# Input stage in seven pieces, fetch steps at the end of each 64, and column numbers read from PSUM, in a two-layer graph kernel

## The diff under test

The change has four parts. The fetch steps become 56 (SyncE) and 60 (ScalarE) of each 64. The input stage loads and normalises x in seven pieces of seven tiles and projects a tile as soon as its piece is normalised; ScalarE instead of VectorE copies the projected tiles out of PSUM; source indices are turned into `gidx` near the end of this loop, and destination indices, edge masks and the other step data are prepared after it. The one-hot matrices of the five layers compare with column numbers held in PSUM rather than in SBUF. TensorE multiplies the identity by itself 56 times before the first tile.

```diff
-OWN_ACT, OWN_SP = 2 * BODY - GROUP, APART - GROUP
+OWN_SP, OWN_ACT = APART - 2 * GROUP, APART - GROUP
...
+    iota_ps = psum[:, BANKS, 0:W]
...
+            load_x(0)
             sp.dma_start(wA[:, :, 0:D], ...).then_inc(w_in, 16)
             sp.dma_start(a_bc, ...).then_inc(a_in, 16)
+            for g in range(1, NB):
+                load_x(g)
...
-            pool.wait_ge(steps_copied, 1)
+            pool.wait_ge(gidx_ready, 1)
             pool.wait_ge(att_sent[0], SENT * (PAIRS + 1))
...
# ScalarE
+            def deviation(g):
+                act.wait_ge(var_ready, g + 1)
+                act.activation(rstd[:, g * U:(g + 1) * U], rstd[:, g * U:(g + 1) * U], ACT.Sqrt).then_inc(std_ready, 1)
+            def save(n):
+                u = n % PAIR
+                if u % U == 0 and n >= PAIR:
+                    act.wait_ge(att_sent[u // U], n // PAIR * SENT)
+                act.wait_ge(proj_ready, n + 3)
+                act.activation(y_slot(u), dps[:, n % 2, 0:PX], ACT.Copy).then_inc(proj_copied, 1)
+            for n in range(NT + 2):
+                if n < NT:
+                    normalise(n)
+                if n >= 2:
+                    save(n - 2)
# VectorE
+            input_statistics(0)
+            scores_columns()
+            layernorm_end(1, 0, U)
+            input_statistics(1)
+            for n in range(NT):
+                g = n // U
+                dve.wait_ge(h_tr, n + 3)
+                dve.wait_ge(proj_ready, n + 1)
+                nc.vector.tensor_copy(tileT[:, n % 2, :, :], tps[:, n % 2, 0:D]...).then_inc(hT_ready, 1)
+                if n % U == 2 and g + 1 < NB:
+                    layernorm_end(g + 2, (g + 1) * U, (g + 2) * U)
+                if n % U == 3 and g + 2 < NB:
+                    input_statistics(g + 2)
...
-            def make_onehot(slot, col):
-                nc.vector.tensor_scalar(onehot[:, slot, :], iota_free[:], loc[:, col], None, ALU.is_equal).then_inc(onehot_ready, 1)
+            def make_onehot(slot, col, columns=iota_ps):
+                nc.vector.tensor_scalar(onehot[:, slot, :], columns, loc[:, col], None, ALU.is_equal).then_inc(onehot_ready, 1)
...
+            nc.vector.tensor_copy(iota_ps, iota_free[:])
# TensorE
+            pe.wait_ge(consts, 1)
+            for _ in range(56):
+                nc.tensor.matmul(agg[:, BANKS - 1, 0:P], ident[:], ident[:], start=True, stop=True)
+            pe.wait_ge(wext_ready, 1)
```

More of the change, by code:

```diff
@@ L179, in program @@
     assert at[0] <= 3 * NODES
+    input_stats = masks.rearrange("p b v e -> p (b v e)")[:, 0:NT * 6].rearrange("p (n k) -> p n k", k=6)
     stats = ybuf[:].rearrange("p u f -> p (u f)")[:, 0:NT * 6].rearrange("p (n k) -> p n k", k=6)
@@ L191, in program @@
     cleared, consts, selectors = S("cleared"), S("consts"), S("selectors")
-    edge_in, src_in, x_in, w_in, a_in = S("edge_in"), S("src_in"), [S("x_in0"), S("x_in1")], S("w_in"), S("a_in")
+    edge_in, src_in, x_in, w_in, a_in = S("edge_in"), S("src_in"), [S(f"x_in{g}") for g in range(NB)], S("w_in"), S("a_in")
+    x_again = [S("x_again0"), S("x_again1")]
+    src_f, srcT, gidx_ready = S("src_f"), S("srcT"), S("gidx_ready")
     dve_step, pool_step = S("dve_step"), S("pool_step")
@@ L308, in _, with load_x @@
         def _(sp):
-            HX = NB // 2 * U
-            sp.dma_start(X[:, 0:HX, :], x[0:HX * P, :].rearrange("(n p) f -> p n f", p=P)).then_inc(x_in[0], 16)
+            def load_x(g):
+                end = min((g + 1) * U, NT - 1)
+                sp.dma_start(X[:, g * U:end, :], x[g * U * P:end * P, :].rearrange("(n p) f -> p n f", p=P)).then_inc(x_in[g], 16)
+            load_x(0)
             sp.dma_start(wA[:, :, 0:D], w_att.rearrange("(c p) f -> p c f", p=P)).then_inc(w_in, 16)
             sp.dma_start(a_bc, a_att.rearrange("h o -> (h o)").partition_broadcast(P)).then_inc(a_in, 16)
+            for g in range(1, NB):
+                load_x(g)
             sp.wait_ge(cleared, 1)
-            for v, chk in ((dst, cur), (src, schk)):
+            sp.dma_start(X[0:LAST, NT - 1, :], x[(NT - 1) * P:N, :]).then_inc(x_in[NB - 1], 16)
+            for v, chk in ((src, schk), (dst, cur)):
                 got = edge_in if v is dst else src_in
@@ L319, in _ @@
                 sp.dma_start(chk[PART:PART + 1, SC - 1, 0:REST], v[(ET - 1) * P:E].rearrange("(p e) -> p e", p=1)).then_inc(got, 16)
-            sp.dma_start(X[:, HX:NT - 1, :], x[HX * P:(NT - 1) * P, :].rearrange("(n p) f -> p n f", p=P)).then_inc(x_in[1], 16)
-            sp.dma_start(X[0:LAST, NT - 1, :], x[(NT - 1) * P:N, :]).then_inc(x_in[1], 16)
             C = P * P
@@ L332, in _ @@
             sp.dma_start(following[PART:PART + 1, SC - 1, 0:REST - 1], dst[(ET - 1) * P + 1:E].rearrange("(p e) -> p e", p=1)).then_inc(edge_in, 16)
-            sp.wait_ge(masks_ready, 1)
-            sp.dma_start(mask_table.rearrange("(c p) x -> p c x", p=P), step_masks.rearrange("p c v e -> p c (v e)")).then_inc(masks_sent, 16)
-            sp.dma_start(any_table.rearrange("(c p) v -> p c v", p=P), step_any).then_inc(masks_sent, 16)
             def send_att(i, count):
@@ L344, in _ @@
             all_tiles(sp, send_att, False)
+            sp.wait_ge(masks_ready, 1)
+            sp.dma_start(mask_table.rearrange("(c p) x -> p c x", p=P), step_masks.rearrange("p c v e -> p c (v e)")).then_inc(masks_sent, 16)
+            sp.dma_start(any_table.rearrange("(c p) v -> p c v", p=P), step_any).then_inc(masks_sent, 16)
             def load_masks(c):
@@ L370, in _ @@
             sp.wait_ge(step_summed, BATCHES[2 * PAIRED + 1][1] + CREDIT)
-            sp.dma_start(X[:, 0:XT, :], x[0:XT * P, :].rearrange("(n p) f -> p n f", p=P)).then_inc(x_in[0], 16)
+            sp.dma_start(X[:, 0:XT, :], x[0:XT * P, :].rearrange("(n p) f -> p n f", p=P)).then_inc(x_again[0], 16)
             sp.wait_ge(step_summed, BATCHES[2 * PAIRED + 2][1] + CREDIT)
-            sp.dma_start(X[:, XT:NT - 1, :], x[XT * P:(NT - 1) * P, :].rearrange("(n p) f -> p n f", p=P)).then_inc(x_in[1], 16)
-            sp.dma_start(X[0:LAST, NT - 1, :], x[(NT - 1) * P:N, :]).then_inc(x_in[1], 16)
+            sp.dma_start(X[:, XT:NT - 1, :], x[XT * P:(NT - 1) * P, :].rearrange("(n p) f -> p n f", p=P)).then_inc(x_again[1], 16)
+            sp.dma_start(X[0:LAST, NT - 1, :], x[(NT - 1) * P:N, :]).then_inc(x_again[1], 16)
             def send_y(k):
@@ L423, in _ @@
                                             bass.IndirectOffsetOnAxis(ap=gidx[:, t + s:t + s + 1], axis=0)).then_inc(att_landed[landing(c)], 16)
-            pool.wait_ge(x_in[0], 32)
+            pool.wait_ge(x_again[0], 16)
             for n in range(NT):
                 if n == HALF * PX // D:
-                    pool.wait_ge(x_in[1], 64)
+                    pool.wait_ge(x_again[1], 32)
                 pool.wait_ge(sums_taken, n + 1)
@@ L450, in _, with normalise @@
         def _(act):
[L453 to L468, removed]
+            def deviation(g):
+                act.wait_ge(var_ready, g + 1)
+                act.activation(rstd[:, g * U:(g + 1) * U], rstd[:, g * U:(g + 1) * U], ACT.Sqrt).then_inc(std_ready, 1)
+            deviation(0)
+            def normalise(n):
+                g = n // U
+                if n % U == 0:
+                    act.wait_ge(norm_ready, g + 1)
+                if n % U == 1 and g + 1 < NB:
+                    deviation(g + 1)
+                act.wait_ge(h_tr, n + 1)
+                act.activation(tileS[:, n % 2, :], X[:, n, :], ACT.Relu, bias=shift[:, n:n + 1], scale=rstd[:, n:n + 1]).then_inc(h_ready, 1)
+            def save(n):
[9 more added lines that the diff above has]
+                    save(n - 2)
             def place_weights(c, at, size):
@@ L502, in _ @@
             act.activation(sqdeg[:], dinv[:], ACT.Sqrt).then_inc(std_ready, 1)
-            act.wait_ge(var_ready, 2)
+            act.wait_ge(var_ready, NB + 1)
             act.activation(rstd[:], rstd[:], ACT.Sqrt).then_inc(std_ready, 1)
-            act.wait_ge(norm_ready, 2)
+            act.wait_ge(norm_ready, NB + 1)
             def second_normalise(i, count):
@@ L577, in _, with layernorm, layernorm_end @@
                 dve.engine_nop().then_inc(sem, 2)
[L580 to L585, removed]
+            def layernorm(stats, n0=0, n1=NT):
                 link(dve.engine_nop())
-                mean, var = meanvar[:, :, 0], meanvar[:, :, 1]
-                link(nc.vector.tensor_tensor(var, stats[:, :, 1], stats[:, :, 4], ALU.subtract))
+                of = slice(n0, n1)
+                mean, var = meanvar[:, of, 0], meanvar[:, of, 1]
+                link(nc.vector.tensor_tensor(var, stats[:, of, 1], stats[:, of, 4], ALU.subtract))
                 link(nc.vector.tensor_tensor(var, var, var, ALU.mult))
                 link(nc.vector.tensor_scalar(var, var, 0.25, EPS, ALU.mult, ALU.add))
-                link(nc.vector.tensor_tensor(mean, stats[:, :, 2], stats[:, :, 5], ALU.add))
```

(106 more changed lines are left out.)

## The program it belongs to

```python
h = relu(layernorm(x))
hh = einsum('nd,hdo->hno', h, W)                 # 4 heads of 64
e = leaky_relu(s1[:, rows] + s2[:, cols], 0.2)   # s1, s2: hh times the halves of a
alpha = exp(e - segment_max(e)) / segment_sum(...)
x = x + relu(segment_sum(alpha * hh[:, cols], rows))
h = relu(layernorm(x))
for k in range(5):
    agg = segment_sum(h[src] * norm, dst)
    h = h @ W0[k].T + agg @ W1[k].T
return x + h
```

## Baseline

| what | value |
|---|---|
| median of three runs | 6632.84 us |
| time of the profiled execution | 6630.58 us, span 6628.5 us |
| PE, DVE, POOL, ACT busy | 78%, 77%, 71%, 13% |
| mean granted TensorE clock | 0.953 of full speed |
| indirect gathers in the five layers | 4025, 952 ns each, 3830.1 us busy |
| one-hot matrices of the layers | 4162, 375 ns each |
| input stage, 80 to 100 us | PE busy 19.58 us, DVE 12.32, ACT 9.45, POOL 0 |
| input stage, 20 to 40 us | PE busy 0, DVE 4.23, DMA share 0.43 |

### One profiled run, no edit

The page is one execution under the profiler, slowest core; times in us unless marked ns, Lnnn a source line. Parts: engine busy times, 40 slices in busy tenths (PEclk is TensorE's granted clock), DMA queues, the critical chain, the costliest instruction groups (busy, mean ns, idle before and its releaser), DMA issues.

```text
span 6628.5 us, 156329 instructions
## 1 busy us (share of the span) xinstructions
PE 5144.1 (78%) x24157; PEld 4086.8 (62%) x24157; DVE 5124.0 (77%) x11928; ACT 833.3 (13%) x3020; POOL 4683.7 (71%) x4941
## 2 busy tenths in 40 slices
PE   4577777658888887888886888886888887777777
PEld 3577766546666665666665666665666665566665
DVE  5677777858888877777786888876888887777777
ACT  1455566410000010000010000000000001000001
POOL 1777777337777776777776777776777777677777
PEclk9789899779999999999998999998999999999999
DMA  3444444233333343333353333344333344333334
GB/s 119 115 120 116 111 117 112 64 114 104 110 109 108 108 138 98 110 109 108 108 144 94 110 109 109 108 132 143 110 109 109 108 114 133 99 110 109 109 108 139
DMA packets 354249, 746.63 MB, mean 113 GB/s; under 512 B 101915, under 2 KB 197970, under 8 KB 353522
## 3 DMA queue, kind: packets, MB, share of 16 engines
q0 software_dynamic: 233136, 640.34, 34.2%
q1 hardware_dynamic: 68372, 58.67, 2.8%
q10 hardware_dynamic: 52014, 40.69, 1.9%
HBM read 686.35 MB, written 52.95 MB: 112 GB/s over the span
## 4 chain that ended last, share of the span: by engine, by line
PE 19%; issue 15%; POOL 9%; DVE 9%; DMA 4%; DVEq 3%; ACTq 3%; ACT 0%
PE psum L1144 19%; POOL RING L441 9%; DMA RING<-y_table,gidx 4%; DVE onehot L764 3%; DVE RING L896 3%; DVE BOTH L896 3%; ACTq L279 2%; DVEq L896 1%; DVEq L240 1%; ACTq L275 1%; DVEq L889 1%; DVEq L764 0%; PE psum L1155 0%; DVE tileT L914 0%; DMA y_table<-ybuf 0%
## 5 line engine op out<-in xcount | busy, mean ns | idle before, releaser
L441 POOL DMA_INDIRECT RING<-y_table,gidx x4025 | 3830.1, 952 | 1438.9 <-issue 1057.2
L1144 PE MATMUL psum<-RING,onehot 128*128 128x256 f32 x16120 | 3851.1, 388 | 882.2 <-DVE onehot L764 327.6
L1144 PEld LDWEIGHTS psum<-RING,onehot 128*128 128x128 f32 x16120 | 2954.3, 191 | 1749.2 <-DVE onehot L764 1050.6
L896 DVE TENSOR_TENSOR BOTH<-BOTH,psum 128x512 f32 x2496 | 1708.1, 684 | 494.3 <-PE psum L1144 486.5
L764 DVE TENSOR_SCALAR onehot<-iota_free,loc 128x256 f32<-128x256 f32 x4162 | 1558.7, 375 | 304.6 <-PE psum L1144 202.5
L896 DVE TENSOR_TENSOR RING<-RING,psum 128x512 f32 x1664 | 1137.6, 684 | 320.5 <-PE psum L1144 319.2
L422 POOL DMA_INDIRECT RING<-att_table,gidx x832 | 802.1, 964 | 387.0 <-issue 237.6
L1052 PE MATMUL psum<-onehot,RING 128*87 128x128 f32 x4992 | 726.2, 305 | 196.4 <-DVE onehot L767 113.5
L1052 PEld LDWEIGHTS psum<-onehot,RING 128*87 128x87 f32 x4992 | 650.7, 177 | 255.7 <-DVE onehot L767 135.7
L481 ACT ACTIVATE RING<-RING 128x64 f32<-128x64 f32 x2496 | 598.5, 335 | 0.3
L799 DVE TENSOR_TENSOR BOTH<-BOTH,psum 87x384 f32 x832 | 456.7, 549 | 126.5 <-PE psum L1052 122.0
(11 more groups left out here) (175 smaller groups left out, 1416.3 us busy)
## 6 DMA issues: line engine op xcount, KB each, us to landing
horner<-y_table ACTq DMA_DIRECT2D x8320, 1.0 KB
wA<-y_table SPq DMA_DIRECT2D x8320, 1.0 KB
RING<-y_table,gidx POOLq DMA_INDIRECT x4025
y_table<-ybuf ACTq DMA_DIRECT2D x196, 128.0 KB
RING<-att_table,gidx POOLq DMA_INDIRECT x832, 2.8
y_table<-ybuf SPq DMA_DIRECT2D x49, 128.0 KB
res_table<-RING SPq DMA_DIRECT2D x1, 6272.0 KB, 25.2
BOTH<-res_table SPq DMA_DIRECT2D x1, 6272.0 KB, 29.4
```

Of the source, the lines that this page charges most:

```text
L441: pool.indirect_dma_start(rows[:, t % BODY, :], None, table, bass.IndirectOffsetOnAxis(ap=gidx[:, t:t + 1], axis=0)).then_inc(rows_landed[ ...
L896: return nc.vector.tensor_tensor(t, t, agg[:, b, :].rearrange("p (w f) -> p w f", w=2), ALU.add)
L1144: last = nc.tensor.matmul(agg[:, s, w * D:(w + 1) * D], onehot[:, s, w * P:(w + 1) * P], fetch[who][:, b, :] if who else rows[:, h * GROUP ...
```

## Timing with the edit

The kernel now needs 1.6% less time.

The changed kernel takes 6526.48 us (median of 4 runs, 6524.33 to 6528.63); the kernel before, run beside it, takes 6633.75 us. The ratio is 0.9841, 95% interval 0.9824 to 0.9858: 107 us faster. The profiled execution took 6528.63 us, with a span of 6526.8 us.

The account below looks back on a forecast made before the run. The prediction took GpSimd, one gather in about 1.25 us, to bound the kernel's steady stretches. Its terms summed as 6633 - 48 - 90 + 25 + 15 = 6535 us, 8 times in 10 between 6490 and 6605 us.

Parts of the forecast that it names:

- The input stage: Before the attention stage: gathers start near 92 us instead of about 140 us, and all of this, about 48 us, comes through.
- the idle products: TensorE's identity products before the first tile: they buy nearly nothing.
- The stall behind ScalarE's first fetch: Step 28 of each layer: GpSimd's 18.3 us wait goes with the fetch at step 60; 18 us in five layers, minus 90 us.
- ScalarE's later storing of the 49 finished tiles: Layer ends: last fetch ends some 39 us later, leaving 98 us for 49 tiles at about 2 us; 5 us a layer, plus 25.
- The column numbers in PSUM: One-hots of the five layers: 375 to about 480 ns, nearly hidden; plus 15 us for tails and layers with more VectorE work.
- The strongest way to the other side: Five layers: longer one-hot makes VectorE the bound at 1.29 us a step, plus 330 us, near 6800 us; chance of slower 0.08.
- The rival account: Posed with the experiments: column numbers in PSUM free VectorE's and GpSimd's way to SBUF, bringing much of the gain; no chance given.

## Review

### Why the prediction was right, and where two of its terms were not

Main cause. GpSimd issues one gather every 1.25 us and bounds most of the kernel, so only what lets it start sooner or removes a stall of it counts. Two such things make the 107 us. Moving the fetch steps alone took the kernel from 6626.8 to 6553.1 us (73.7 us): before, TensorE reached step 28 of a layer, whose rows ScalarE fetches, while these 128 row fetches were still on their way (they take some 65 us), waited 24.8 us in the second of the five layers, and GpSimd stalled 17.4 to 18.6 us behind it (30.8 us in the first layer), 103 us in all five. At step 60 the rows have landed, and the wait is gone. The input stage in pieces alone gave 44.0 us, because the first gather starts at 93.5 us instead of 140.3. The column numbers in PSUM alone cost 8 us. The three together make 109.7 us, and the whole change measured 107.3; the first two together, tried as one kernel, gave 117.2 us where their sum is 117.7. The parts add up.

The input stage, forecast at 48 us: right but for a few us. The first gather was forecast at 92 us and came at 96.5 us in the profiled execution, so 44 us and not 48; 39 us of them were left at the first gather of the five layers. The forecast that the idle products (TensorE's 56 multiplications of the identity before the first tile) bring nearly nothing held: without them the ratio was 0.9842 instead of 0.9841.

The stall behind ScalarE's first fetch: right in its mechanism, too small in one place. "18 us in each of five layers, minus 90 us" took the second layer for all. The first layer's stall was 30.8 us, so 103 us stood to be gained.

ScalarE's later storing of the 49 finished tiles, charged with 25 us: wrong. ScalarE does end its last fetch later, in layer 2 with 95 us from its first tile to its last where it had 132, but it starts on the last tile within 0.1 us of VectorE's last addition. With the fetch steps moved alone, the stretches from the last gather of a layer to the first of the next grew by 8.3 us over five layers, not 25, and that growth fits one more step without a gather among the last 16. The step that failed is the comparison of 49 tiles at 2 us with the time left: the two were equal, which means just in time, and 5 us a layer were still charged. The 2 us a tile themselves are near the truth, as ScalarE took 2.1 us each for the first 42 tiles in layer 1 of the kernel before; the row named for them, 2340 to 2350 us of that kernel, shows four tiles in 10 us, 2.5 us each.

What was missing: SyncE's fetch, moved from step 60 to 56, is late in the two layers where SyncE first copies the 6.3 MB residual table, out in layer 1 and back in layer 4. The small load of row indices behind the copy was held in its issue for 16.5 and 19.8 us, where it takes 0.25 us in layer 2. The fetches of layer 1 began at 1400.8 us, 23 us after the first gather, and GpSimd lost 6.2 us in layer 1 and 12.1 us in layer 4. With ScalarE's fetch at step 56 and SyncE's at step 60 they fell to 1.5 and 9.0 us.

So the sum was nearer than its terms, and that is luck. 13 us of stall, some 17 us of the storing and 5 to 7 us of the column numbers' cost (below) were given away; 18 us of new stall and 4 to 9 us of the head start were not seen; and the 98 us forecast came out 9 us below the measured 107.

The column numbers in PSUM, plus 15 us: right in size for the operation (375 to about 480 ns forecast, 475 measured) and near in its cost (8 us alone; with them back in SBUF the changed kernel's ratio went from 0.9841 to 0.9825, some 10 us, though those intervals overlap). The cost sits in one layer: layer 1 takes 1050.9 us with PSUM and 1030.9 us with SBUF, as a second dense term makes VectorE and TensorE there as slow as GpSimd. In the others the extra 0.1 us a step is hidden behind GpSimd, and something is even won (below). The Trainium skill (VectorE: DVE Perf Modes, "Why PSUM operands drop a tier") says that a float32 operand in PSUM holds VectorE to its plain mode, as two read ports are only to be had in SBUF. The trace agrees in direction: 375 ns from SBUF, 475 from PSUM.

The strongest way to the other side, VectorE as the bound of all five layers at 1.29 us a step and 6800 us, did not happen. In 2500 to 2520 us of the changed kernel, in layer 2, PE does 77 products in 20 us while GpSimd stays at 15.11 us busy, its full pace. Layer 1 alone shows a little of it: with only the column numbers moved, 394 gathers instead of 398 are issued there in 500 us.

The rival account, that column numbers in PSUM free the way to SBUF for GpSimd and bring much of the gain, fell: alone they made the kernel slower. But it has some truth that the prediction left out. Long gathers (over 960 ns) nearly vanish with the numbers in PSUM, from 50 to 63 of 805 in a layer to 0 to 10, and the mean gather falls from 952 to 946 ns. Between two executions with equal gathers in the attention stage, layers 2, 3 and 5 took 2.4 to 3.5 us less each with PSUM than with SBUF. With SBUF, 257 of the 494 gathers in whose last third a one-hot started, 0.65 to 0.85 us after the gather's start, were long, and nearly all of them ended 0.11 to 0.12 us before the end of that one-hot; with PSUM it was none of 718. The Trainium skill (SBUF — State Buffer, "SBUF: two separate sides") says that GpSimd can't write descriptors while VectorE runs an operation in a two-port mode. The trace agrees in part: a one-hot from SBUF that starts late in a gather lengthens about every second one, by 0.15 us at most, but the median gather starts 1.25 us after the one before it beside one-hots from either memory. Why the others pass unharmed was not isolated.

### What to carry to other kernels

Find the engine whose pace never changes, and price each part of a change by the time it takes from that engine's stalls; off that chain, a quarter more time in an operation (375 to 475 ns, 4160 times) cost 8 us in the end and not 400. Look for the one stage where the hidden operation is not hidden: here it cost 20 us in layer 1 and won up to 3.5 us in others, so column numbers in SBUF for layer 1 and in PSUM for the rest would seem best, which no run tried. A slow helper that refills a buffer is waited for at the head of each stage, not in its middle, so give its first use the latest place in the stage, and look at what else stands in its queue in every stage, since the one helper that copied a table first was late in just those two. Work that is just in time costs nothing until something waits for it: here 5 us a layer had been charged, and no wait came.

### What the runs showed of the hardware

- The same gather, beside a VectorE memset at 140 us of the kernel before and in the middle of a layer, keeps its pace of 1.25 us. From one execution to the next it differs a little: in six of the eight the median gather took 946 ns and the next started 1.251 us after it, in two 949 ns and 1.254 us, in the attention stage as in the layers. Over 4857 gathers that is some 14 us, so a few us between two profiled kernels say little unless a stage that no edit touches shows the same pace in both.
- A gather was lengthened when a one-hot read from SBUF started 0.65 to 0.85 us after it (257 of 494 took over 960 ns, at most 1096), and not when the one-hot read PSUM (0 of 718, in the kernel without the idle products).
- A plain fetch of a row of 1 KB, issued by ScalarE or SyncE, costs its queue about 0.5 us (128 in some 65 us), with a 0.22 us issue instruction in it. A 6.3 MB copy issued ahead on SyncE held back a load of 0.5 KB behind it, although the program has no wait for the copy there: the issue instruction of the load took 16.5 us behind the copy of layer 1 and 19.8 us behind that of layer 4, against 0.25 us in layer 2. The fetches, which wait for the loaded indices, began 1.1 and 1.5 us after the copy's landing.
- TensorE's granted clock was 0.50 (1.2 GHz of 2.4) in the stretch of the old stall, 2520 to 2540 us, where PE was busy for 4.5 us of 20 after 8.0 us in the 20 before, and 0.99 in 2540 to 2560 us, where PE was busy for 18.4 us of 20. With the stall gone it stays at 1.00 from 2480 to 2520 us; since GpSimd sets the pace, this is worth nothing that these runs show.
